# A 1-core embedding and interaction kernel: a filter's high and low parts made in eight pieces, and one transposition moved

### Which function is being tuned?

```python
e = jnp.stack([tbl_0[ids[:, 0]], ..., tbl_31[ids[:, 31]]], axis=1)      # (512, 32, 32)
x0 = prev = e
for W in (filter_0, filter_1):                                          # (1, 32*32, 128), (1, 32*128, 128)
    z = jnp.einsum('bhd,bmd->bhmd', x0, prev)
    b, h, m, d = z.shape
    cur = jax.nn.relu(jnp.einsum('bpd,pn->bnd', z.reshape(b, h * m, d), W[0]))
    prev = cur
    outs.append(cur)
z = jnp.sum(jnp.concatenate(outs, axis=1), axis=-1)
h = jnp.concatenate([z.reshape(b, -1), dense_ctx], axis=1)
h = jnp.maximum(h @ W_top1 + b_top1, 0.0)
h = jnp.maximum(h @ W_top2 + b_top2, 0.0)
y = h @ W_top3
```

### What does the change do?

The high part of the second filter was one ScalarE copy of 128x4096 and the low part one VectorE subtraction of 128x4096; each is now eight instructions of 128x512, and each piece of VectorE waits for the same piece of ScalarE. TensorE waits for all eight. Chunk 1's transposition (two ScalarE copies into `turn_in` and VectorE's transposition into `turned`) stood ahead of the spreads of chunk 0; ScalarE now does it behind its first spread (step 2), VectorE behind its three.

```diff
--- before.py
+++ after.py
@@ -69,6 +69,8 @@
 DVE_Z1_HALF, DVE_Z1, DVE_Z2, PE_Z2, ACT_Z2 = 8, 12, 16, 22, 25
 
 LAST_TABLES = 6
+W1_PIECES = 8
+FIRST_COPIES = 3
 WARM_UP = 16
 
 
@@ -128,6 +130,7 @@
         dense_sb = sb("dense_sb", [P, B], FP32R)
         z1 = x4[0]
 
+        w1_flat = w1_sb[:].rearrange("p h n -> p (h n)")
         free = w1_sb[:].rearrange("p h n -> p (h n)")
         a1 = free[:, 0:H1 // P * B].rearrange("p (k b) -> p k b", b=B)
         a2 = free[:, H1 // P * B:(H1 + H2) // P * B].rearrange("p (k b) -> p k b", b=B)
@@ -517,16 +520,18 @@
             act.wait_ge(w0_done, 1)
             nc.scalar.copy(w0_high[:], w0_sb[:, SPLIT[0] - 1:SPLIT[-1], :]).then_inc(w0_high_done, 1)
             act.wait_ge(w1_in, 16)
-            nc.scalar.copy(w1_high[:], w1_sb[:].rearrange("m h n -> m (h n)")).then_inc(w1_high_done, 1)
+            for piece in range(W1_PIECES):
+                nc.scalar.copy(w1_high[:, piece * 512:(piece + 1) * 512],
+                               w1_flat[:, piece * 512:(piece + 1) * 512]).then_inc(w1_high_done, 1)
             act.wait_ge(dense_in, 8 * 16)
             act.wait_ge(dense_zeroed, 2)
             for row in range(0, P, F):
                 for raw, split in zip(dense_raw, (wt1_dense, dense_sb)):
                     nc.scalar.copy(split[row:row + DENSE, :], raw[row:row + DENSE, :]).then_inc(dense_high, 1)
+            act.wait_ge(first_fields_ready, FIRST_COPIES)
+            act_spread(2)
             act_turn_waits(act, 1)
             act_turn(act, 1)
-            act.wait_ge(first_fields_ready, 3)
-            act_spread(2)
             act.wait_ge(first_turned, 1)
             nc.scalar.copy(x4[0][:], first_bank[0][:]).then_inc(x4_copied, 1)
             act_spread(3)
@@ -699,9 +704,11 @@
             dve.wait_ge(w0_high_done, 1)
             nc.vector.tensor_tensor(w0_low[:], w0_sb[:, SPLIT[0] - 1:SPLIT[-1], :], w0_high[:].bitcast(FP32),
                                     ALU.subtract).then_inc(w0_done, 1)
-            dve.wait_ge(w1_high_done, 1)
-            nc.vector.tensor_tensor(w1_low[:], w1_sb[:].rearrange("m h n -> m (h n)"), w1_high[:].bitcast(FP32),
-                                    ALU.subtract).then_inc(w1_low_done, 1)
+            for piece in range(W1_PIECES):
+                dve.wait_ge(w1_high_done, piece + 1)
+                at = slice(piece * 512, (piece + 1) * 512)
+                nc.vector.tensor_tensor(w1_low[:, at], w1_flat[:, at], w1_high[:, at].bitcast(FP32),
+                                        ALU.subtract).then_inc(w1_low_done, 1)
             nc.vector.memset(wt1_dense[:].bitcast(FP32), 0.0).then_inc(dense_zeroed, 1)
             nc.vector.memset(dense_sb[:].bitcast(FP32), 0.0).then_inc(dense_zeroed, 1)
             dve.wait_ge(dense_high, 8)
@@ -722,10 +729,10 @@
             first_copy(F, 0, SHIFTS)
             dve.wait_ge(first_gathered[1], LAST_TABLES * 16)
             first_copy(F - LAST_TABLES, F - LAST_TABLES, F)
-            dve_turn(dve, 1)
-            dve.wait_ge(first_fields_ready, 3)
+            dve.wait_ge(first_fields_ready, FIRST_COPIES)
             for step in (-1, 1, 0):
                 nc.vector.tensor_copy(spread_out(step), first_fields(step)).then_inc(dve_wide, 1)
+            dve_turn(dve, 1)
             for step in FIRST_PAIRS:
                 dve_pair(dve, 0, 0, step)
             dve_low16(dve, 0)
@@ -836,7 +843,7 @@
         def _(pe):
             pe.wait_ge(w0_in, 5 * 16)
             pe.wait_ge(w0_done, 4)
-            pe.wait_ge(w1_low_done, 1)
+            pe.wait_ge(w1_low_done, W1_PIECES)
 
             pe.wait_ge(first_gathered[0], (F - LAST_TABLES) * 16)
             keep_busy(WARM_UP, warm_bank)
```

### Where does the old version spend its time?

How to read it: one execution, slowest core, us unless ns; L and a number is a source line. 1 busy time by engine, 2 the same in 40 slices (tenths; PEclk the granted TensorE clock), 3 DMA queues, 4 the chain that set the end, 5 groups by cost and what they waited for, 6 DMA issues and landing times.

```text
span 881.2 us, 18094 instructions
## 1 busy us (share of the span) xinstructions
PE 832.6 (94%) x3608; PEld 669.4 (76%) x3608; DVE 771.7 (88%) x2425; ACT 724.7 (82%) x2425; POOL 662.0 (75%) x645
## 2 busy tenths in 40 slices
PE   0189999999999999999999999999999999999998
PEld 0068888888887788887888878888888888888875
DVE  4248999999998999998999999999999999999995
ACT  2248889988888899888888988888889988888883
POOL 7777898878887888868888878876677766666662
PEclk9999999999999999999999999999999999999999
DMA  7035776667667666666677666766776667657540
GB/s 197 12 88 129 176 170 148 134 127 172 153 152 168 156 151 142 127 158 154 155 174 166 145 135 130 169 145 151 171 168 141 133 135 158 153 138 171 96 93 5
DMA packets 78622, 124.42 MB, mean 141 GB/s; under 512 B 34177, under 2 KB 36993, under 8 KB 78594
## 3 DMA queue, kind: packets, MB, share of 16 engines
q0 software_dynamic: 22240, 68.17, 40.9%
q1 hardware_dynamic: 56354, 55.96, 21.0%
HBM read 54.99 MB, written 3.05 MB: 66 GB/s over the span
## 4 chain that ended last, share of the span: by engine, by line
PE 80%; POOL 9%; issue 5%; DVE 3%; DMA 2%; ACT 0%; POOLq 0%; DVEq 0%; ACTq 0%
PE bank L879 68%; PE bank L819 10%; POOL rows L349 4%; DVE acc L780 2%; POOL pair_low L384 2%; DMA parts<-parts 1%; POOL w_sb L368 1%; POOL rows_next L399 1%; PE bank L885 1%; POOL parts L361 1%; PE bank L911 1%; PE bank L850 1%; DVE acc L790 0%; POOL half L368 0%; DMA rows<-table_dram,ids_sb 0%
## 5 line engine op out<-in xcount | busy, mean ns | idle before, releaser
L560 ACT ACTIVATE parts<-bank,x 128x128 f32<-128x128 f32 x2048 | 588.0, 379 | 98.3 <-PE bank L879 87.2
L780 DVE SCALAR_TENSOR_TENSOR acc<-bank,x,acc 128x128 f32<-128x128 f32 x1792 | 484.2, 341 | 44.6 <-PE bank L879 44.6
L879 PE MATMUL bank<-w_high,cur_high 128*128 128x512 f32 x1024 | 402.3, 393 | 0.8 <-ACT cur_high L507 0.7
L879 PE MATMUL bank<-w_low,cur_high 128*128 128x512 f32 x1024 | 399.5, 390 | 0.0
L879 PE MATMUL bank<-w_high,cur_low 128*128 128x512 f32 x992 | 388.3, 391 | 0.0
L879 PEld LDWEIGHTS bank<-w_high,cur_high 128*128 128x128 f32 x1024 | 192.3, 188 | 48.2 <-DVE acc L780 6.4
L879 PEld LDWEIGHTS bank<-w_low,cur_high 128*128 128x128 f32 x1024 | 192.4, 188 | 40.0
L879 PEld LDWEIGHTS bank<-w_high,cur_low 128*128 128x128 f32 x992 | 186.2, 188 | 40.6
L384 POOL TENSOR_TENSOR pair_low<-pair,pair_high 128x512 fp32r<-128x512 f32 x124 | 158.8, 1300 | 22.0 <-ACT pair_high L496 19.2
L368 POOL TENSOR_TENSOR half<-parts 128x512 f32<-128x512 f32 x64 | 82.8, 1293 | 120.0 <-DMA parts<-parts 119.9
L399 POOL DMA_INDIRECT rows_next<-table_dram,ids_next x96 | 97.9, 1019 | 30.6 <-issue 30.3
(11 more groups left out here) (96 smaller groups left out, 557.9 us busy)
## 6 DMA issues: line engine op xcount, KB each, us to landing
parts<-parts POOLq DMA_DIRECT2D x126, 512.0 KB, 6.7
shifts<-x_scratch SPq DMA_DIRECT2D x155, 256.0 KB, 3.9
x<-x_scratch SPq DMA_DIRECT2D x31, 256.0 KB, 2.9
x_scratch<-turned SPq DMA_DIRECT2D x124, 24.0 KB
rows_next<-table_dram,ids_next POOLq DMA_INDIRECT x96, 5.0
wt<-w_top_dram SPq DMA_DIRECT2D x2, 512.0 KB, 9.1
rows<-table_dram,ids_sb POOLq DMA_INDIRECT x32, 2.4
w_sb<-w_ab_dram SPq DMA_DIRECT2D x1, 256.0 KB, 3.0
```

The costliest lines, as they stand in the source:

```text
L560: ins = nc.scalar.activation(parts[q][ab][:, at:at + N2], act_bank[ab][:, i * N2:(i + 1) * N2], ACT.Copy, scale=x0[u][:, h, 2 * q + ab:2 * ...
L780: nc.vector.scalar_tensor_tensor(out=dst, in0=dve_bank[e % 2 * 2 + ab][:, i * N2:(i + 1) * N2], scalar=x0[u][:, h, 2 * q + ab:2 * q + ab + ...
L879: return nc.tensor.matmul(dst[:], cur_half[u][:, cols], w1_half[:, fields], **flags)
```

### How long did it take before?

| | us |
|---|---|
| time, median of 3 (lowest to highest) | 885.71 (884.96 to 886.36) |
| the profiled execution: its own time / its span | 882.99 / 881.2 |
| TensorE busy in the span | 832.6 (94%) |
| VectorE / ScalarE / GpSimd busy | 771.7 (88%) / 724.7 (82%) / 662.0 (75%) |
| one gather issue on GpSimd (L349, x32): median / longest | 0.944 / 4.804 |
| first and last of these issues start at | 3.2 / 46.4 |
| granted TensorE clock, mean, as a share of full speed | 0.998 |

### Did it help?

New time over old: 0.9964, so close to no change.

| | before | after |
|---|---|---|
| median, us | 884.99 (7 runs, 882.87 to 886.36) | 882.07 (7 runs, 881.49 to 883.33) |
| span of the profiled execution, us | 881.2 | 880.2 |
| longest gather issue (L349, now L352), us | 4.80 | 1.45 |
| VectorE's copy of the last rows starts (the last gather has landed) | 48.88 | 45.51 |
| TensorE's transposes of chunk 0: start, length | 50.35, 4.43 | 46.21, 3.03 |

The ratio of the times is 0.9964, with a 95% interval of 0.9949 to 0.9979: the kernel became about 3 us faster. The two profiled executions differ by only 1.0 us, because the one of before (882.99 us) is among the fastest of its kernel; what it was spared is told under the reasons.

What follows compares the result with a forecast made beforehand. Until TensorE starts chunk 0, GpSimd's 32 gather issues bound the kernel; afterwards TensorE is nearly always busy, so start-up savings should reach the end. 885.7 - 3.2 - 0.85 + 0.2 gives about 881.9 us, range 880.0 to 883.8.

Steps and rivals of the forecast that it cites:

- the pieces: Start-up gather issues: eight short subtractions give back all but about 0.6 us of the 3.86 us lost, minus 3.2 us.
- falls into step with the pieces: GpSimd under VectorE's pieces: one delayed issue aligns with their boundaries, leaving about 0.6 us of the 3.86 us lost.
- the order: Chunk 0's start: moving chunk 1's transposition behind VectorE's spreads frees 0.85 us, with 0.2 us charged against it.
- The 0.2 us: Charge for chunk 1's later trip through DRAM; most lateness was to be covered by VectorE's wait for TensorE's products.
- the 1.6 us: VectorE's first pair of chunk 1: predicted some 1.6 us late against TensorE's new position.

### Why was the prediction right in sum, and which step failed?

**Main cause: the pieces shorten one stretched gather issue.** The kernel went from 884.99 to 882.07 us, and with the eight pieces alone from 886.25 to 882.49 us on a chip where the whole change took 882.79. Before, one of the 32 gather issues lay under a single VectorE subtraction of 128x4096 and took 4.80 us instead of 0.94. In eight pieces the longest issue took 1.45 us, and the last gather landed 3.37 us sooner. When the subtraction alone was made one instruction again, with ScalarE still in eight pieces, the issue took 5.14 us and ended 0.81 us after the subtraction, and the one execution took 886.5 us. The prediction put this step at 3.2 us: right in mechanism, and a little low in size, as the last landing came 3.37 to 3.82 us sooner than before in the four profiles with eight pieces. It also held that GpSimd gets in at a boundary and then falls into step with the pieces; the traces agree, since one issue was stretched and the next two, though under the pieces, were not.

The Trainium skill, SBUF — State Buffer, section "Who interferes with whom", says that a VectorE instruction with two SBUF inputs and a GpSimd instruction that reads SBUF hold a shared read port against each other for a whole instruction, and that the one that starts first goes first. The subtraction has two SBUF inputs, the gather's ids lie in SBUF, and the traces agree: 4.80 us under one long instruction, 1.45 under eight short ones. Who goes first is not settled by the starts that the profile records, though: in the near tie told below the engine recorded 0.06 us ahead was the one that was held.

**The step that failed: moving chunk 1's transposition behind the spreads frees 0.85 us and only 0.2 us of it is lost.** The first half is right: the first transpose of chunk 0 came 0.77 us sooner after the last landing. But with the order alone the kernel took 885.88 us against 886.20 (ratio 0.9996, 0.9983 to 1.0010), and beside the pieces the order took nothing off (882.79 against 882.49 us). Each comparison is uncertain by about 1 us, so some tenths may be hidden in it; none shows.

The 0.2 us was under-charged. In the profile of after, chunk 1's shifts landed 12.74 us after the last gather instead of 11.80, and TensorE was 2.17 us further ahead by then (0.77 from the order, 1.40 from the clock, told below). So VectorE, which does its first pair of chunk 1 before its sums, waited 3.40 us for them instead of 0.28, and TensorE then waited 1.02 us for VectorE. Without the clock's part the pair was 1.71 us late, close to the 1.6 us that the prediction worked out; wrong was how little of it would reach TensorE. Whether this wait is all that the order loses is open. In a second execution of the same kernel the two waits were 2.64 and 0.29 us, and TensorE reached chunk 2 as early as an execution with the pieces alone at the full clock (51.65 against 51.72 us after the last landing), but the last chunk 1.1 us later in the span (829.43 against 828.30 us). The warning was in the trace of before: VectorE already waited 0.28 us there. With 24 warm-up matmuls instead of 16 and nothing else changed, TensorE was 1.41 us further ahead and that wait grew to 2.30 us.

**What the prediction did not see: the granted clock.** The profiled execution of before made chunk 0's 24 transposes at the 1.2 GHz level in 4.43 us, the one after at 2.4 GHz in 3.03 us, and the windows of its granted clock showed it (0.50 from 51 to 53 us). A full clock is worth 1.2 to 1.5 us up to the second layer, and the first chunks keep it: the same kernel with the eight pieces alone reached chunk 2's last first-layer product 51.72 us after the last landing with the full clock and 52.88 us with the lower one. At the last chunk these two executions stood level (828.30 and 828.28 us).

The fall is rarer after the change. The mean granted clock of a whole run was 0.998 in the three profiles with a fall and 1.0 in the five without, so it tells the two apart, as far as eight profiles show. It was below 1.0 in 27 of 34 runs of the kernel before, 7 of 12 with the eight pieces alone, 4 of 12 with the order alone, 2 of 13 with the whole change, and none of 10 with the kernel before and 24 warm-up matmuls instead of 16. TensorE's idle time ahead of the transposes was 1.35 to 2.66 us in the profiles with the order, 1.43 us with 24 warm-up matmuls and 2.48 to 2.91 us with neither. It does not decide alone: the clock fell after 2.03, 2.48 and 2.75 us of idle and stayed full after 2.66 and 2.91 as well as after 1.35 to 1.78. What else decides is open. The 24 warm-up matmuls brought the kernel of before from 886.20 to 884.42 us, 1.8 us less (0.7 to 2.9). With the order the fall was rarer too, and no gain in time shows. The clock does not explain what the change gained either: the pieces alone, with a fall in most of their runs, gained as much.

The Trainium skill, TensorE: Matmul & The Clock Gate, section "What's actually happening", says that how many matmuls run at the slow clock at a kernel's start varies between runs of the same kernel. That is said of a kernel's start; here the same variation stands some 45 us in, as the two profiles of the pieces alone show, one with a fall ahead of chunk 0's transposes and one without.

**Why the profiled pair shows 1.0 us and the medians 3.** TensorE was 5.54 us ahead at the second layer's start, 4.12 us at chunk 2, 2.20 us at the last chunk, and 0.95 us at the end. Of the last 1.25 us, 1.04 us is a near tie between two engines. VectorE adds up the first layer's sums, from SBUF, just as GpSimd adds two halves, from SBUF too. The timeline of before:

```profile
845.61 2.43 POOL L368 TENSOR_TENSOR w_sb<-parts 128x512 f32<-128x512 f32 x1 [2.90 <-DMA parts<-parts]
...
845.67 1.22 DVE L755 TENSOR_TENSOR w_sb<-sum 128x1024 f32<-128x1024 f32 x1
```

And after:

```profile
843.32 1.29 POOL L371 TENSOR_TENSOR w_sb<-parts 128x512 f32<-128x512 f32 x1 [2.90 <-DMA parts<-parts]
...
843.43 2.26 DVE L762 TENSOR_TENSOR w_sb<-sum 128x1024 f32<-128x1024 f32 x1
```

Where GpSimd started 0.06 us ahead of VectorE, VectorE finished first and GpSimd took 2.43 us; where it started 0.11 us ahead, VectorE took 2.26 us instead of 1.22, on the path to the end. All seven other profiles have the second outcome (VectorE 2.25 to 2.27 us), so the execution of before was the lucky one. GpSimd's start is recorded first in all eight, 0.06 us ahead where it was held and 0.10 to 0.12 us ahead where it was not. The loss between chunk 2 and the last chunk (about 1.9 us) comes in steps at chunks 6, 10 and 14, where TensorE or its weight loads partly wait for GpSimd's `pair_low`. Those waits add up to 1.0 us of TensorE before and 1.6 after, which covers part of it; the rest stays open, beside a spread of before's own times from 882.87 to 886.36 us.

So it is partly luck that the sum of 881.9 us came so close to 882.07. It started from 885.7 us, where seven runs of before have their median at 884.99: the fall that it forecast is 3.8 us, the measured one 2.9 (3.5 us where the whole change was measured again). It held 0.65 us for the order that the runs do not show, some tenths too little for the pieces, and nothing for the clock.

### What carries over to other kernels?

A long VectorE instruction with two SBUF inputs delays a GpSimd gather issue until it ends; where the chain of waits runs through the issues, cut it into short pieces. Here each took about 0.6 us, one issue was still stretched by 0.2 to 0.5 us, and the eight took 4.99 us where the one had taken 4.43. A reorder that helps one engine's start only counts if the data for its next stage comes earlier too: look for the first wait on a DMA behind it, since an engine that waits there already can give the head start back. Before comparing two profiles stage by stage, compare the granted clock in each and look for near ties, and judge by the medians. How often a stretch falls to the lower clock can be counted from the mean granted clock of every run, where one profile shows a single case.

### What was not expected of the hardware?

- The contention goes both ways and is decided within 0.1 us: a VectorE addition of 128x1024 took 1.22 or 2.26 us, and a GpSimd addition of 128x512 took 2.43 or 1.29 us, depending on which held the other. Both read from SBUF.
- After 2.03 us of idle the granted clock was down to 0.50 in one execution; after 2.91 us it was still 1.00 in another. The fall lengthened 24 transposes from 3.03 to between 4.20 and 4.50 us. Eight more warm-up matmuls took the share of runs with a mean granted clock below 1.0 from 16 of 23 to none of 10.
